# Four x0 rows of 32 partitions in each copied tile, a second xk with its map halves exchanged, and weights used where they land

## What was changed

`x0rep` now has 11 tiles instead of 20. Nine full tiles hold four different x0 rows, each on 32 partitions, and meet maps 0..31 and 32..63 in the order in which `xk` holds them (tiles 0 to 8). The same nine copies are used again as tiles 10 to 18, against `xkx`, a copy of `xk` whose quarters are swapped in pairs (32 partitions each) by four DMAs that ScalarE issues after it has written `xk`. Copies are loaded in six sets, 22 DMAs a block instead of 39, and a set is refilled once the last group of layer 2 that uses it is done. The rows of the weights are loaded in the matching order, by more and smaller DMAs, those of layer 2 from ScalarE's queue, straight to where TensorE reads them; the copies of the 33 whole tiles are gone. The groups of layers 1 and 2 change their order, and the split groups are now tiles (2, 3), (6, 7) and (12, 13): before, the split ones were third, seventh and ninth of ten, now they are second, fourth and eighth. In layer 2, ScalarE and VectorE work on the end of layer 1 (the `direct` half, then its sum) around the first two groups.

```diff
-SPLIT = {0: (), 1: ((4, 5), (10, 11), (14, 15)), 2: ((4, 5), (10, 11), (14, 15))}
+SPLIT = {0: (), 1: ((2, 3), (6, 7), (12, 13)), 2: ((2, 3), (6, 7), (12, 13))}
...
-MID = 4
+Q = 32
+N_REPS = 11
...
+    FULL = F // 4
+    EXCHANGED = FULL + 1
+    assert F == 4 * FULL + 3 and MAPS == 2 * Q and TILES[1] == 2 * FULL + 2 and N_REPS == FULL + 2
+
+    def rep_of(t):
+        return t if t < EXCHANGED else FULL + 1 if t == TILES[1] - 1 else t - EXCHANGED
+
+    REP_SETS = [(0, 1), (2, 3), (4, 5), (6, 7), (FULL - 1, FULL + 1), (FULL,)]
+
+    def reps_needed(g):
+        return [i for i, r in enumerate(REP_SETS) if any(rep_of(t) in r for t in g)]
+
+    def rep_loads(i):
+        return 2 if REP_SETS[i] == (FULL,) else P // Q
...
-    GROUPS[1] = GROUPS[2] = pairs[:MID] + [(STACK - 1, STACK)] + pairs[MID:]
+    GROUPS[1] = GROUPS[2] = pairs[:EXCHANGED // 2] + [(STACK - 1, STACK)] + pairs[EXCHANGED // 2:]
...
+    FREED_BY = {r: next(g for g in reversed(GROUPS[2]) if r in reps_needed(g)) for r in range(len(REP_SETS))}
...
-        x0rep = sb("x0rep", [P, TILES[1], COLS])
+        x0rep = sb("x0rep", [P, N_REPS, COLS])
         staged = x0rep[:].rearrange("p t c -> p (t c)")
-        w_whole = sb("w_whole", [P, n_of["whole"], S_OUT])
+        w_raw = sb("w_raw", [P, sum(TILES.values()), S_OUT])
...
+        xkx = {1: sb("xkx1", [P, COLS]), 2: sb("xkx2", [P, COLS])}
...
+        def load_weights(queue, l):
+
+            w = cin_w[l]
+            row = S_OUT
+            per_h = MAPS * row
+            for q in range(P // Q):
+                for order, first in ((0, AT[l]), (1, AT[l] + EXCHANGED)):
+                    k = Q * ((q + order) % 2)
+                    queue.dma_start(w_raw[q * Q:(q + 1) * Q, first:first + FULL, :],
+                                    bass.AP(w.tensor, q * per_h + k * row, [[row, Q], [4 * per_h, FULL], [1, row]])
+                                    ).then_inc(s_wraw, 16)
+            flat = w.rearrange("h k s -> (h k) s")
+            queue.dma_start(raw(l, FULL, P), flat[4 * FULL * MAPS:4 * FULL * MAPS + P, :]).then_inc(s_wraw, 16)
+            for q in range(2):
+                k = (F - 1) * MAPS + Q * (1 - q)
+                queue.dma_start(w_raw[q * Q:(q + 1) * Q, AT[l] + STACK, :], flat[k:k + Q, :]).then_inc(s_wraw, 16)
...
-            def load_x0rep(b, t):
-                for j in range(ROWS[1][t] // MAPS):
-                    h = 2 * t + j or F
-                    row = block_rows(b)[h:h + 1, :]
-                    sp.dma_start(x0rep[j * MAPS:(j + 1) * MAPS, t, :],
-                                 row.broadcast_to((MAPS, COLS))).then_inc(s_x0rep[t], 16)
+            def load_x0rep(b, i):
+
+                reps = REP_SETS[i]
+                rows = block_rows(b)
+                if reps == (FULL,):
+                    for j in range(2):
+                        h = 4 * FULL + j
+                        sp.dma_start(x0rep[j * MAPS:(j + 1) * MAPS, FULL, :],
+                                     rows[h:h + 1, :].broadcast_to((MAPS, COLS))).then_inc(s_x0rep[i], 16)
+                    return
+                for q in (0, 2, 1, 3):
+                    h = 4 * reps[0] + q or F
+                    last = FULL + 1 in reps
+                    n = 1 if last and q >= 2 else 2
+                    up = F - 1 - h if last else 4
+                    row = rows[h:h + 1, :]
+                    sp.dma_start(x0rep[q * Q:(q + 1) * Q, reps[0]:reps[n - 1] + 1:reps[1] - reps[0], :],
+                                 bass.AP(row.tensor, row.offset, [[0, Q], [up * COLS, n], [1, COLS]])
+                                 ).then_inc(s_x0rep[i], 16)
 
             def heads(b):
 
@@ -455,26 +505,24 @@
             write_block(0, 1, 4)
             rest_of_x0b(0, Run(prologue), 0)
 
-            sp.wait_ge(s_wcopy, N_WHOLE)
-            sp.wait_ge(s_whigh, N_HIGH)
-            sp.wait_ge(s_wlow, N_LOW)
+            sp.wait_ge(s_wsum, 1)
             run = Run(prologue)
-            for g in GROUPS[1]:
-                if g == GROUPS[1][-1]:
-                    sp.wait_ge(s_prod, run.products(run.find(0, 0)[-1]))
-                    sp.wait_ge(s_dram, 4 * 16)
-                    heads(1)
-                for t in g:
-                    load_x0rep(0, t)
+            for i in range(len(REP_SETS)):
+                load_x0rep(0, i)
+            sp.wait_ge(s_prod, run.products(run.find(0, 0)[-1]))
+            sp.wait_ge(s_dram, 4 * 16)
+            heads(1)
...
                 for n, g in zip(run.find(2, i), GROUPS[2]):
-                    sp.wait_ge(s_prod, run.products(n))
-                    for t in g:
-                        load_x0rep(b + 1, t)
+                    freed = [r for r in reps_needed(g) if FREED_BY[r] == g]
+                    if freed:
+                        sp.wait_ge(s_prod, run.products(n))
+                    for r in freed:
+                        load_x0rep(b + 1, r)
...
+            load_weights(act, 2)
...
                 mm.then_inc(s_xk[l + 1], 1)
+                act.wait_ge(s_xk[l + 1], b + 1)
+                for q in range(P // Q):
+                    act.dma_start(xkx[l + 1][q * Q:(q + 1) * Q, :], xk[l + 1][(q ^ 1) * Q:((q ^ 1) + 1) * Q, :]
+                                  ).then_inc(s_xkx[l + 1], 16)
...
-            for l, t in tiles_of("whole"):
-                r = ROWS[l][t]
-                dve.tensor_copy(w_whole[0:r, w_at[l, t], :], raw(l, t, r)).then_inc(s_wcopy, 1)
...
-                        if l == 1:
-                            for t in g.tiles:
-                                dve.wait_ge(s_x0rep[t], (b + 1) * 16 * (ROWS[l][t] // MAPS))
-                        in0 = x0rep[:, g.tiles[0]:g.tiles[0] + size, :]
-                        in1 = xk[l][:]
+                        exchanged = g.tiles[0] >= EXCHANGED
+                        if g.tiles[-1] == STACK:
+                            dve.wait_ge(s_xkx[l], (b + 1) * (16 * P // Q))
+                        if l == 1 and not exchanged:
+                            for i in reps_needed(g.tiles):
+                                dve.wait_ge(s_x0rep[i], (b + 1) * (16 * rep_loads(i)))
+                        at = [rep_of(t) for t in g.tiles]
+                        in0 = x0rep[:, at[0]:at[-1] + 1:max(1, at[-1] - at[0]), :]
+                        in1 = (xkx if exchanged else xk)[l][:]
...
-            pe.wait_ge(s_wcopy, N_WHOLE)
+            pe.wait_ge(s_wraw, 16 * N_WRAW)
+            pe.wait_ge(s_wsum, 1)
...
-                        mm = contract(l, w_whole[0:r, w, :], prod[0:r, g.slot + k, :], start, False)
+                        mm = contract(l, raw(l, t, r), prod[0:r, g.slot + k, :], start, False)
```

More of the change, by code:

```diff
@@ L52 @@
 N_MLPW = 7
-N_WRAW = 4 + 2 * 3
+N_WRAW = 2 * 11 + 2 * 3
 class Group:
@@ L200, in cin_tower @@
             n_of[kind(l, t)] += 1
+    AT = {l: sum(TILES[m] for m in range(l)) for l in range(3)}
     def tiles_of(what):
@@ L262, in room @@
                 start += size
[L263 to L267, removed]
+            assert start <= (N_REPS - 1) * COLS
+        W0_T = TILES[0] * S_OUT
+        parts = room((N_S * (HIGHS + 1), N_S * HIGHS, N_S * LOW, N_S, N_S, N_S, N_S * P), W0_T)
+        small_tables = prod[:].rearrange("p r c -> p (r c)")[:, 0:N_S * LOW * D].rearrange(
+            "p (f c) -> p f c", c=LOW * D)
         reached = next(parts).rearrange("p (f j) -> p f j", j=HIGHS + 1)
@@ L302, in cin_tower @@
         s_wsum = sem("pair_weights_added")
-        s_wcopy = sem("whole_weights_copied")
         s_whigh = sem("high_weights_made")
@@ L311, in cin_tower @@
         s_x0b = [sem(f"x0b{i}_loaded") for i in range(B_RING)]
-        s_x0rep = [sem(f"x0rep{t}_loaded") for t in range(TILES[1])]
+        s_x0rep = [sem(f"x0rep_set{i}_loaded") for i in range(len(REP_SETS))]
         s_prod = sem("products_done")
@@ L318, in cin_tower @@
         s_xk = {1: sem("xk1_ready"), 2: sem("xk2_ready")}
+        s_xkx = {1: sem("xkx1_exchanged"), 2: sem("xkx2_exchanged")}
         s_read = [sem(f"z{l}_evacuated") for l in range(3)]
@@ L355, in first_turns @@
                     yield i, slice(d, d + BANK // BB), next(banks)
-        RAW = {1: 0, 2: TILES[1] * S_OUT, 0: 2 * TILES[1] * S_OUT}
-        RAW_T = RAW[0] + TILES[0] * S_OUT
+        w0_sum = w_raw[:, AT[0]:AT[0] + TILES[0], :].rearrange("p t s -> p (t s)")
+        w0_turned = staged[:, 0:W0_T]
         def raw(l, t, rows):
-            return staged[0:rows, RAW[l] + t * S_OUT:RAW[l] + (t + 1) * S_OUT]
-        N_WHOLE, N_HIGH, N_LOW = n_of["whole"], n_of["split"] + 2 * n_of["stack"], n_of["split"] + n_of["stack"]
+            return w_raw[0:rows, AT[l] + t, :]
+        N_HIGH, N_LOW = n_of["split"] + 2 * n_of["stack"], n_of["split"] + n_of["stack"]
         blk = ctx.enter_context(nc.Block())
@@ L381, in _, with load_w0 @@
             sp.dma_start(dense_sb[:], dense_ctx.rearrange("(t p) f -> p t f", p=P)).then_inc(s_dense, 16)
[L382 to L387, removed]
+            load_weights(sp, 1)
```

(24 more changed lines are left out.)

## The program it belongs to

```python
# e: 39 embedding rows of 16 numbers per example, gathered by ids; 512 examples in 8 blocks of 64
x0 = xk = e                                     # b, 39, 16
for idx, (W, b) in enumerate(((w0, b0), (w1, b1), (w2, b2))):
    z = relu(einsum('bhd,bkd,hks->bsd', x0, xk, W) + b)   # S = 128 outputs
    xk, direct = (z[:, :64], z[:, 64:]) if idx != 2 else (None, z)
h = concatenate([sum_d(all direct), dense_ctx], axis=1)
y = relu(relu(h @ W_top1 + b_top1) @ W_top2 + b_top2) @ W_top3
```

## Where the time went without the edit

| what | value |
|---|---|
| time, median of 3 runs | 720.51 us (719.99 to 720.73) |
| profiled execution, span | 719.4 us |
| TensorE busy | 665.9 us (93%) |
| VectorE busy | 604.6 us (84%) |
| ScalarE busy | 202.8 us (28%) |
| one product, 128x2048 f32 | 2272 ns mean, 161 of them |
| one rounding of a product, 128x2048 (ScalarE) | 1910 ns mean, 48 of them |
| one low part, 128x2048 (VectorE) | 2287 ns mean, 48 of them |
| x0rep loads | 312, 256 KB each, 9.2 us from issue to landing |
| HBM traffic over the span | 176 GB/s |

### One profiled run, no edit

One profiled execution on the slowest core, in us unless ns is written; L12 is line 12 of the kernel. 1 busy time (PEld: TensorE's weight loads), 2 busy tenths in 40 slices (PEclk: granted clock), 3 DMA queues, 4 the chain that ended last, 5 costly groups with the idle time before them and its releaser, 6 DMA issues.

```text
span 719.4 us, 6498 instructions
## 1 busy us (share of the span) xinstructions
PE 665.9 (93%) x1939; PEld 354.1 (49%) x1939; DVE 604.6 (84%) x374; ACT 202.8 (28%) x224; POOL 226.5 (31%) x143
## 2 busy tenths in 40 slices
PE   3436888999999999999999999999999999999997
PEld 3312343554545554555445454555455545554454
DVE  9754656999899998998899889999899889987480
ACT  0122122322234222531232224222342224223221
POOL 7577880006888700028788400000000000000000
PEclk9859898999999999999999999999999999999998
DMA  7669995897469944996399828984599349930000
GB/s 245 174 194 226 247 243 143 205 235 203 156 159 229 230 154 131 232 234 194 94 236 237 228 80 195 233 214 148 151 232 236 135 128 236 237 84 0 1 0 1
DMA packets 47699, 124.80 MB, mean 173 GB/s; under 512 B 11258, under 2 KB 18004, under 8 KB 47573
## 3 DMA queue, kind: packets, MB, share of 16 engines
q1 hardware_dynamic: 40359, 120.35, 66.4%
q0 software_dynamic: 4320, 1.11, 1.6%
q10 hardware_dynamic: 3004, 3.13, 1.4%
HBM read 122.01 MB, written 4.91 MB: 176 GB/s over the span
## 4 chain that ended last, share of the span: by engine, by line
PE 84%; DMA 6%; SPq 4%; POOL 3%; DVE 2%; issue 1%; ACT 0%; DVEq 0%
PE z L882 79%; DMA x0b<-x_dram 5%; SPq L422 3%; POOL emb L523 3%; PE spare L960 1%; DVE prod L813 1%; PE spare L864 1%; DMA emb<-in_tbl_dram,ids_sb 1%; PE spare L954 1%; PE spare L953 1%; DMA x_dram<-turned 0%; PE spare L956 0%; SPq L415 0%; DMA ids_sb<-in_ids_dram 0%; DVE w_low L740 0%
## 5 line engine op out<-in xcount | busy, mean ns | idle before, releaser
L882 PE MATMUL z<-prod,w_whole 128*128 128x512 f32 (+1 forms) x1056 | 475.3, 602 | 18.1 <-DVE prod L813 18.1
L813 DVE TENSOR_TENSOR prod<-x0rep,xk 128x2048 f32<-128x2048 f32 (+1 forms) x161 | 360.2, 2272 | 34.9 <-ACT xk L592 22.3
L882 PEld LDWEIGHTS z<-prod,w_whole 128*128 128x128 f32 (+1 forms) x1056 | 203.1, 193 | 249.8 <-issue 235.3
L523 POOL DMA_INDIRECT emb<-in_tbl_dram,ids_sb x135 | 225.5, 1670 | 178.3 <-PE spare L864 127.0
L628 ACT ACTIVATE high<-prod 128x2048 fp32r<-128x2048 f32 x48 | 91.7, 1910 | 218.0 <-DVE prod L813 137.7
L775 DVE TENSOR_TENSOR low<-prod,high 128x2048 fp32r<-128x2048 f32 x48 | 109.8, 2287 | 30.5 <-ACT high L628 30.5
L813 DVE TENSOR_TENSOR prod<-x0b,x0a 117x2048 f32<-117x2048 f32 (+1 forms) x33 | 64.7, 1963 | 19.5 <-DMA x0b<-x_dram 19.4
L882 PE MATMUL z<-high,w_high 128*128 128x512 f32 x192 | 76.6, 480 | 1.0 <-ACT high L628 1.0
L592 ACT ACTIVATE xk<-z,bias 64x512 f32<-64x512 f32 x64 | 43.7, 683 | 115.0 <-PE z L882 114.5
L882 PE MATMUL z<-low,w_high 128*128 128x512 f32 x192 | 54.0, 405 | 8.0 <-DVE low L775 8.0
L882 PE MATMUL z<-high,w_low 128*128 128x512 f32 x192 | 59.6, 391 | 0.0
(11 more groups left out here) (75 smaller groups left out, 158.6 us busy)
## 6 DMA issues: line engine op xcount, KB each, us to landing
x0rep<-x_dram SPq DMA_DIRECT2D x312, 256.0 KB, 9.2
x0b<-x_dram SPq DMA_DIRECT2D x56, 468.0 KB
x0a<-x_dram SPq DMA_DIRECT2D x8, 468.0 KB
x_dram<-turned SPq DMA_DIRECT2D x16, 156.0 KB
emb<-in_tbl_dram,ids_sb POOLq DMA_INDIRECT x135
w_cols<-in_L_rec_w_dram ACTq DMA_DIRECT2D x1, 760.5 KB
w_rows<-in_L_rec_w_dram ACTq DMA_DIRECT2D x1, 760.5 KB
x0rep<-in_tbl_dram SPq DMA_DIRECT2D x7, 78.1 KB
```

The source lines that it names most:

```text
L523: pool.indirect_dma_start(emb[:, f, :], None, tables[f], bass.IndirectOffsetOnAxis(ap=column(f), axis=0)).then_inc(s_gather, 16)
L813: dve.tensor_tensor(dst, in0, in1, ALU.mult).then_inc(s_prod, 1)
L882: mm = pe.matmul(z[l][:, cols], weights, data[:, cols], start=start, stop=stop)
```

## Timing with the edit

The kernel now needs 3.8% more time.

The changed kernel takes 747.16 us (median of 4 runs, 746.86 to 750.62), the kernel before 720.25 us beside it: a ratio of 1.0384 over the single runs, 95% interval 1.0356 to 1.0412. The change costs 27 us; 719.5 us was forecast.

What follows compares the result with a forecast made beforehand. TensorE was taken to bound the steady part, with VectorE having only 11 us to spare in two blocks. From 720.5 us, minus 13 in the first block, plus 12 over eight blocks, came 719.5 us, range 706 to 732 us.

Steps and rivals of the forecast that it cites:

- the gain: First block: TensorE ends layer 1 there 10 to 15 us earlier, taken as 13 us, as later groups no longer wait for loads.
- the loss: Each block: four more ScalarE issues and a split second group in layer 2 make TensorE wait, 12 us over eight blocks.
- TensorE bounds the steady part and fewer loads bring nothing there: Steady part: TensorE is busy for all 153.00 us of two blocks; no matmuls or products are removed, so no gain.
- The first block gains 13 us because its copies no longer queue: First block, layer 1: copies of a block fall from 10.2 to 5.5 MB, or by 20 us; TensorE ends 13 us earlier.
- the weights harmless: Start of kernel: the removed weight copies were off the path that released the first product; no time was put on them.
- The new start of layer 2 costs 1.5 to 2 us a block: Layer 2 start: TensorE waits 1.1 us for the split second group, perhaps 1.5 to 2 us with the next split group.
- four groups of 3.4 us from 193.48 us: Layer 2 start: TensorE's groups before it wants the split second group's rounded product, at about 210.5 us; rounding ends near 211.6.
- The other side: Layer 2 start: waits reach 3 us a block as VectorE does not catch up, about 732 us; slower by over 0.2%: 0.40.

## Looking back

### Why the prediction was wrong

The change made the kernel slower, 747.16 us against 720.25. The main cause is that VectorE and ScalarE no longer keep ahead of TensorE in the repeated part: each block takes 4.7 us more. Two blocks, from one start of ScalarE's reading of z1 (the result of layer 1) into `xk` to the second next, take 162.7 us against 153.3. TensorE's waits from 190 to 520 us show it; there are none in the kernel before, and after:

```profile
PE z L934 <- ACT high L681: 5.9, 4, 2.2
PE z L934 <- DVE low L822: 4.5, 11, 1.3
```

Three parts of the change do it. With the order and the issues put back and 18 of the 22 reloads of a block left out (later blocks then use the first block's copies), two blocks took 153.3 us again and the kernel 714.6 us. Taken back one at a time from the changed kernel, the parts shorten two blocks by these amounts: the group order with its early split groups 3.8 us (162.7 to 158.9), the four DMAs that swap the quarters of `xk`, issued by ScalarE ahead of the direct half, 3.2 us (to 159.5), the late reload of the x0 copies 2.1 us (to 160.6, with the 18 reloads left out). The sum, 9.1 us, is nearly the whole 9.4. The single sizes are good to about 1 us: the first two of these runs and the changed kernel each have a block with a stretch of lower clock (see the last section). In the pairs of blocks without one the lengths are 162.1, 157.6 (order), 158.9 (issues) and 160.6 us (reload), which gives 4.5, 3.2 and 1.5 us, of 8.8.

In the profiled executions, whose spans differ by 25.8 us, the first reading of z1 comes 2.9 us earlier, the stretch from there to the last one is 30.3 us longer, and the end after it is 1.6 us shorter. The forecast had put 13 us on the gain and 12 us on the loss.

- **TensorE bounds the steady part and fewer loads bring nothing there.** Right. The DMA share fell from 0.77 to 0.50 there and no block got shorter; with the three parts taken back, two blocks took the same 153.3 us, at a DMA share of 0.29.

- **The first block gains 13 us because its copies no longer queue.** The mechanism is right, the size was wrong. From the first product to the first reading of z1 the time fell from 73.9 us (47.40 to 121.29) to 65.4 us (53.00 to 118.36), 8.5 us. VectorE's waits in that stretch, for the copies and for the `x0b` loads behind them, fell from 19.9 to 12.7 us. And the first product itself came 5.6 us later, so 2.9 us were left. What was left varies from run to run: the six kernels with the new weight loading start the first product at 51.0 to 53.0 us and read z1 first at 116.6 to 121.7 us; in the two with the old one it is 47.4 and 46.8, and 121.3 and 120.5 us. The forecast had called the weights harmless, looking only at the copies taken away. The chain of waits shows what it missed. Before:

```profile
29.11 4.19 DMA emb<-in_tbl_dram,ids_sb
...
41.41 7.88 DMA x0b<-x_dram
```

and after:

```profile
29.18 8.15 DMA emb<-in_tbl_dram,ids_sb
...
45.45 9.55 DMA x0b<-x_dram
```

  The last gathered rows land 4 us later, and all behind them moves. Ahead of that the weights of layers 1 and 2 are loaded by 22 DMAs on two queues, where there were four on one. That these delay the gathers is read from the trace and wasn't tried by itself.

- **The new start of layer 2 costs 1.5 to 2 us a block.** The mechanism is right: the trace shows the four issues (2.44 us), the sum 1.51 us late, the product and rounding of the split group behind it, and TensorE standing 1.20 us where 1.1 was forecast. (The forecast speaks of four groups of 3.4 us from 193.48 us; five lie between that and its 210.5 us, which is the right time.) The step that failed is the end of the sum: it put only "perhaps 1.5 to 2 us" on that place and the next split group, and let VectorE recover after it. VectorE has 11 us to spare in two blocks, but, as the traces read, it needed that to keep its lead, and the split groups, each with a rounding and a second pass of VectorE, take the lead away as soon as it is small. The rows of ScalarE's waits from 190 to 520 us (total us, times, longest) show the lead. Before, it often had its product and waited for TensorE to free the buffer:

```profile
ACT high L628 <- DVE prod L813: 70.6, 11, 8.6
...
ACT high L628 <- PE z L882: 43.0, 12, 5.4
```

  After, its roundings wait for VectorE alone, 20 times:

```profile
ACT high L681 <- DVE prod L864: 98.0, 20, 6.8
```

  The order and the issues together are worth 7.0 us in two blocks, 3.5 us a block, twice what was forecast. The order needs no issues to do harm: put on the kernel before by itself, it gave 733.6 us, 11.5 us more than that kernel beside it. The issues need no new order either: with the old order put back the changed kernel still took 735.9 us, and moving the issues as well brought it to 722.4 us. Whether the place of the split groups or that of the last two tiles does the harm was not tried apart. The new order also lets VectorE wait for `x0b` just ahead of layer 2 (14.0 us in four blocks after, 1.4 before), but the product behind that wait still waits 0.5 us for `xk`, so at that place it costs nothing.

  On issuing, the Trainium skill, "DMA: Bandwidth & Descriptors", section "Issuing engines are not separate DMA queues", says that issuing from several engines only saves the sequencer's time to start the DMA, usually small beside the DMA. In this trace it was not small: each of the four issues took 0.61 us of ScalarE, 2.44 us in all, where one 128 KB copy took 2.3 us from issue to landing; and ScalarE had the direct half to deliver.

- **The late reload was not in the forecast at all.** It counted the loads and not when they may start. A copy used twice in layer 2 is free only after its second use, so the reload of the x0 copies starts later: the reload began 22 us after z1's reading (385.04 after 362.81) instead of 5.5 us (357.65 after 352.13), and sets wanted at once in layer 1 came 0.8 and 2.3 us too late for VectorE. With order and issues put back this is what remains: two blocks take 155.65 us, 1.2 us a block, and it goes when 18 of the 22 reloads are left out as well.

- **The other side was named and priced too low.** The forecast's other case was waits of 3 us a block at the start of layer 2, because VectorE does not catch up, with 732 us. It was this mechanism, at 3.5 us a block, with 1.2 us of the late reload beside it and a gain of 2.9 us at the start instead of 13. The range ended at 732 us.

### What to carry to other kernels

Where one engine is always busy and another at 93%, the second has no time to give away: what counts is how far it is ahead at each place where a chain through three engines (product, rounding, low part) starts, and work put on an engine that looks 70% idle counts if it stands in that chain. A buffer used twice halves its loads and also moves the first moment at which it may be refilled; look up both. When loads are cut or rearranged at the start of a kernel, follow the transfer that the first product waits for, as other transfers may now run beside it.

### What the runs showed beyond this

The last group of layer 2 ran at 2.4 GHz throughout in three kernels (both with 18 reloads left out, and the one with order and exchange put back) and partly at 1.2 GHz in the other five. Before and after, its eight matmuls took 5.35 us with a granted clock of 0.67 over that stretch; with order and exchange put back they took 3.65 us at 1.00, the full 2.4 GHz. These rows are of the kernel before and of the one with order and exchange put back:

```profile
704.78 5.35 PE L882 MATMUL z<-prod,w_whole 128*128 128x512 f32 x8
```

```profile
708.52 3.65 PE L934 MATMUL z<-prod,w_raw 128*128 128x512 f32 x8
```

In both kernels the same 16 small matmuls of the last layers come just ahead. The profiles show the difference of 1.7 us; why the clock fell in one and not in the other stays open. It belongs to the 4 us by which the end, from the last reading of z1, is shorter with order and exchange put back (61.9 us against 65.9), and so to the better total; the other 2.4 us are idle time of TensorE.

The clock also fell in the repeated part, which it never did in the kernel before. In the changed kernel TensorE stood 2.24 us for ScalarE's rounding, and then the granted clock was 0.50 (1.2 GHz) from 214.5 to 217.5 us. The stretches of the runs with the issues moved (0.67 from 412 to 416 us) and with the order put back (0.68 from 252 to 256 us) followed waits of 1.96 and 2.39 us. With both put back a wait of 2.0 us had no such stretch behind it, so the length of the wait does not tell by itself. The pairs of blocks with such a stretch are 1.2 to 2.6 us longer than the others of the same kernel.
